# One block for the first stage and the heads, a scale for each weight part, positions on 8 by 128 tokens, and loads placed by need

## The chip, the cores and the metric

One Trainium2 chip, all 8 cores. Each core computes every second block of 64 rows of one of four sequences, with no exchange between cores. The metric is the device time in microseconds of the slowest core.

## The reference

What is computed is one layer of a small language model on tokens `x` of shape (4, 1024):

```python
pos = j - last_sep + 2              # token 4 is a separator; 1 behind the first pad token
h = take(weights, pos)              # table rows, (4, 1024, 256) float32
h = h + attention(layernorm(h))     # 16 heads of 64; k and v from a latent of 128 columns
h = h + ffn(layernorm(h))
# attention: latent = x @ w_kv_down; k, v = split(latent @ w_kv_up); q = x @ w_q
#            softmax(causal(q k^T / 8)) v, then @ w_out
# ffn: h = x @ (ternary(w_fc) * scale).T + gate * (x @ v.T @ fast_b.T @ u.T)
#      out = relu(h)^2 @ (ternary(w_proj) * scale).T
```

`w_kv_down` is 256x128, `w_kv_up` 128x2048 (its first half gives k, its second half v), `w_q` 256x1024. All of them are float32 and are used as pairs of float16, a high part and the rest, each part scaled by a power of two that is taken from the largest absolute value of the matrix.

## The kernel before, in words

The program of a core consists of three blocks, and the engines meet at the end of each.

**First block.** VectorE turns the 1024 tokens, laid out twice on 2 partitions, into marked places (`found`, L305) and scans them (`last_found`, L307). TensorE transposes the result into 8 columns, and VectorE forms `pos_idx` (L310 to L319), for which it needs `start_b`, a 4-byte value spread over 128 partitions by a DMA of ScalarE's queue. GpSimd then issues 8 gathers of 128 table rows each into `emb` (L269). SyncE's queue has in the meantime asked for `u`, `fast_b`, the whole of `w_kv_up` (`wkvu_f`) and the whole of `w_q` (`wq_f`), ScalarE's for `v`, `w_kv_down` (`wkvd_f`) and `gate`.

VectorE takes the largest values of all three matrices (L324), in order, and only then, with one transpose and one matmul on TensorE (L478, L480), the scales `winv` of all three. The rows of `emb` are worked on in two groups g of four tiles. For each group VectorE forms `statistics` (L332 to L337), ScalarE the root, VectorE `norm_scales` (L343 to L354, of which L354 normalises two tiles and ScalarE's L426 the other two). TensorE transposes (L504), ScalarE and VectorE split the result into `xT` high (L434) and low (L362), TensorE multiplies by `w_kv_down` (`latent`, L491), and the split of that gives `latT` (L439, L367). VectorE also sums the rows of `w_proj` (L404) in this block. SyncE asks for `w_proj`, `resid`, `w_out` and `w_fc` once all gathered rows are there.

**Second block.** It runs in slots s from -4 to 17, one head to a slot. In the three slots before -1 TensorE makes k and q of the first two pairs of heads and the first v (`jobs_of`), ScalarE and VectorE split each result, and SyncE lays the parts out by DMA (`lay_out`, L710 to L716). Slot -2 begins with the first row maxima of a head (TensorE L1087, VectorE L1017). GpSimd begins this block with memsets (L730 to L748), among them one of 4096 elements on one partition of `k2` (L734, 'k' in the rows). VectorE copies `alive_col` into `v_hi` (L1002). From slot 0 on ScalarE forms exponentials (L832) and, in named slots, the signs of `w_proj` and `w_fc` (L841, L849). VectorE sums the rows of `w_fc` in slots 1 and 2 and takes the maxima of `w_out` in slots 4 and 6.

**Third block.** It holds the rest of the output projection, the second layer norm (from L1352) and the feed-forward part.

Each engine runs its own list in the order written, and waits on semaphores. A DMA queue starts its transfers in the order in which they were asked for.

## Time and profile before

| | us |
|---|---|
| median of 3 runs | 239.44 (239.17 to 240.65) |
| profiled execution | 240.68 |
| its span (core 0, the slowest) | 238.3 |
| spans of cores 0 to 7 | 238.3, 228.2, 234.7, 228.2, 227.8, 238.1, 226.1, 226.8 |
| busy of the span on core 0: TensorE, VectorE, ScalarE, GpSimd | 75%, 68%, 55%, 46% |

The span goes from a core's first instruction to its last. Times in the rows are in microseconds from the start of that core's span, and durations are in microseconds where a timeline shows them.

### The profile page before, as it was taken

What the parts mean: (1) busy time and instruction counts of PE and PEld (TensorE: products, weight loads), DVE (VectorE), ACT (ScalarE), POOL (GpSimd) and SP (SyncE); (2) the same over time, 40 slices, a digit from 0 to 9 for tenths busy, and PEclk for the clock granted to TensorE, in tenths of its full rate; (3) what the DMA queues carried; (4) which work ended last, traced back from release to release, by engine and by line L of the source; (5) the groups of instructions that cost most, each with busy time, mean ns of one, the idle gap of its engine ahead of it and who ended that gap; (6) DMA issues with size and microseconds to landing.
All of it is one profiled execution on the core that took longest, in us unless ns stands there. A gap on an engine that the chain in (4) does not pass through costs nothing. (4 is left out here: it accounts for less than half of the span.)

```text
span 238.3 us, 5377 instructions; the slowest of 8 cores (226.1 to 238.3 us)
## 1 busy us (share of the span) xinstructions
PE 178.4 (75%) x2079; PEld 128.0 (54%) x2079; DVE 162.9 (68%) x379; ACT 131.0 (55%) x238; POOL 110.5 (46%) x144
## 2 busy tenths in 40 slices
PE   0110136547869999999999999996986988968781
PEld 0110023113336767777677676785774877836561
DVE  5231698774997898888987677778982423585455
ACT  2002074425378897878777787774385434155560
POOL 5470300080036667666557666584499610034450
PEclk9999999999999999999999999999799599999999
DMA  4899299024553324433244224422000000000002
GB/s 72 244 162 73 60 232 335 5 44 98 123 127 73 85 57 101 101 69 73 63 102 95 63 61 88 99 57 49 0 3 0 3 0 3 0 0 3 0 3 89
DMA packets 13773, 17.37 MB, mean 73 GB/s; under 512 B 3362, under 2 KB 9778, under 8 KB 13620
## 3 DMA queue, kind: packets, MB, share of 16 engines
q1 hardware_dynamic: 12772, 15.83, 28.3%
q0 software_dynamic: 384, 1.05, 4.8%
q8 instruction: 17, 0.28, 0.5%
q10 hardware_dynamic: 592, 0.15, 0.3%
q14 instruction: 8, 0.07, 0.1%
HBM read 6.51 MB, written 0.52 MB: 30 GB/s over the span
## 5 line engine op out<-in xcount | busy, mean ns | idle before, releaser
L756 POOL TENSOR_TENSOR prob_lo<-prob 128x448 f16<-128x448 f32 (+1 forms) x80 | 76.3, 956 | 56.4 <-ACT prob L832 53.8
L832 ACT ACTIVATE prob<-ps,coef 128x448 f32<-128x448 f32 (+1 forms) x80 | 58.5, 734 | 30.3 <-PE ps L1074 29.9
L1118 PE MATMUL ps<-v_hi,prob 128*128 128x65 f16 x320 | 40.0, 197 | 2.1 <-POOL prob_lo L756 2.1
L1119 PE MATMUL ps<-v_lo,prob 128*128 128x64 f16 x320 | 40.0, 196 | 0.0
L1071 PE MATMUL ps<-q,k 128*128 128x512 f16 (+7 forms) x128 | 35.5, 295 | 1.6 <-DMA q<-max_row 1.6
L1074 PE MATMUL ps<-q,k 65*128 65x512 f16 (+7 forms) x128 | 36.4, 296 | 0.0
L1118 PEld LDWEIGHTS ps<-v_hi,prob 128*128 128x128 bf16 x320 | 31.3, 100 | 6.0 <-POOL prob_lo L756 1.5
L1119 PEld LDWEIGHTS ps<-v_lo,prob 128*128 128x128 bf16 x320 | 29.8, 101 | 8.1 <-issue 0.4
L1121 PE MATMUL ps<-v_hi,prob_lo 128*128 128x65 f16 x256 | 33.9, 196 | 0.0
L1087 PE MATMUL ps<-k,q 128*128 128x512 f16 (+1 forms) x96 | 30.7, 347 | 0.6 <-DVE row_max L1026 0.4
L1023 DVE CUSTOM_DVE_ANT_0 masked_scores<-ps,causal_f 128x512 bf16<-128x512 f32 x32 | 22.0, 688 | 9.4 <-PE ps L1087 9.3
L1073 PE MATMUL ps<-tri,ident_h 128*128 128x64 bf16 x128 | 25.1, 196 | 0.0
L1121 PEld LDWEIGHTS ps<-v_hi,prob_lo 128*128 128x128 f16 x256 | 24.5, 99 | 0.0
L1293 POOL TENSOR_TENSOR r_sq<-relu 128x256 f32<-128x256 f32 x16 | 9.9, 621 | 29.7 <-ACT relu L1332 28.6
L1026 DVE TENSOR_REDUCE row_max<-ps 128x1 f32<-128x512 f32 x32 | 21.8, 682 | 0.3 <-PE ps L1087 0.3
L1148 PE MATMUL ps<-latT,wkvu 128*128 128x512 f16 x48 | 14.8, 378 | 2.5 <-PEq L227 1.7
L1074 PEld LDWEIGHTS ps<-q,k 65*128 65x128 f16 x128 | 12.8, 100 | 5.8 <-issue 0.6
L1143 PE MATMUL ps<-xT,wq 128*128 128x512 f16 x48 | 12.6, 378 | 3.7 <-DVE k_pair L918 2.8
L1410 DVE TENSOR_TENSOR rT<-r_sq,rT 128x256 f16<-128x256 f32 x16 | 9.2, 592 | 8.2 <-ACT rT L1317 8.2
L1155 PE MATMUL ps<-wkvu,latT 128*128 128x256 f16 x84 | 13.7, 272 | 0.6 <-DVE v_lo L922 0.3
L1071 PEld LDWEIGHTS ps<-q,k 128*128 128x128 f16 x128 | 12.7, 100 | 2.3 <-issue 1.9
L1073 PEld LDWEIGHTS ps<-tri,ident_h 128*128 128x128 bf16 x128 | 12.8, 101 | 1.3
(219 smaller groups left out, 406.6 us busy)
## 6 DMA issues: line engine op xcount, KB each, us to landing
k<-k_pair SPq DMA_DIRECT2D x48, 128.0 KB, 2.4
q<-q_pair SPq DMA_DIRECT2D x48, 64.0 KB, 2.0
wkvu_f<-L_attn_w_kv_up SPq DMA_DIRECT2D x1, 1024.0 KB, 14.0
wq_f<-L_attn_w_q SPq DMA_DIRECT2D x1, 1024.0 KB, 22.3
wpr_f<-L_ffn_w_proj SPq DMA_DIRECT2D x1, 1024.0 KB, 8.7
wo_f<-L_attn_w_out SPq DMA_DIRECT2D x1, 1024.0 KB, 11.0
wfc_f<-L_ffn_w_fc SPq DMA_DIRECT2D x1, 1024.0 KB, 13.0
resid<-emb SPq DMA_DIRECT2D x2, 256.0 KB, 9.5
```

What stands on the lines that cost most here:

```text
L756: pool.tensor_tensor(prob_lo[:, h % 2, span], prob[:, h % 2, span], prob[:, h % 2, :].bitcast(BF16)[:, 2 * span.start + 1:2 * span.stop:2] ...
L832: act.activation(prob[:, h % 2, g_at[g]:g_at[g] + g_width[g]], ps[:, S_BANK + n % 2, 0:g_width[g]], ACT.Exp, bias=coef[:, 3:4], scale=coef ...
L1023: dve.tensor_tensor_reduce(masked_scores[:, :], bank, causal_f[:, :], 1.0, MASKED, ALU.add, ALU.max, best).then_inc(mx_red, 1)
L1026: dve.tensor_reduce(best, bank, AX_X, ALU.max).then_inc(mx_red, 1)
L1071: pe.matmul(dst, k1[:, r, keys], q1[:, r, qs], start=True, stop=False)
L1073: pe.matmul(dst[:, 0:BLK], ident_h[:, :], tri[:, :], start=False, stop=False)
L1074: ins = pe.matmul(dst, k2[0:HD + 1, r, keys], q2[0:HD + 1, r, qs], start=False, stop=True)
L1087: ins = pe.matmul(bank[:, o:o + w], q1[:, r, P * t:P * (t + 1)], k1[:, r, key:key + w], start=(m == 0), stop=(not shared))
L1118: pe.matmul(dst, p_hi, v_hi[:, par, kt, a, :], start=(kt == 0), stop=False)
L1119: pe.matmul(dst[:, 0:HD], p_hi, v_lo[:, par, kt, a, :], start=False, stop=False)
L1121: pe.matmul(dst, prob_lo[:, e, o:end], v_hi[:, par, kt, a, :], start=False, stop=False)
L1148: ins = pe.matmul(bank, wkvu[:, wl, P * p:P * (p + 1)], latT[:, xl, BANK * half:BANK * (half + 1)], start=(m == 0), stop=(m == 2))
```

## The change

The first two blocks become one, so the first stage and the heads are in the same lists and no engine waits for the others between them.

- **Positions.** The tokens lie on 8 partitions of 128. VectorE marks separators and pads in two operations, scans each, and TensorE transposes the scans and hands the ends of the 8 rows to all partitions. Two scans of 8 elements carry them on.
- **Scales.** The weights are five parts with a scale each: KVD (`w_kv_down`), WK and WV (the halves of `w_kv_up`), WQ0 and WQ1 (the halves of `w_q`). `weight_top` takes the maximum of a part and lays it on a diagonal, `weight_share` is a 128x128 matmul with ones, `weight_scale` reduces the result and makes `winv` in five operations. KVD and WK are done ahead of the statistics, WQ0 within the second group, WV and WQ1 in slots -4 and -3.
- **Loads.** SyncE asks for the tokens and WK at once, for WQ0 when the first gathered tile is there, for WV and WQ1 when the fourth is, for `resid`, `fast_b`, `v`, `gate` and `u` when the eighth is. `w_proj`, `w_fc` and `w_out` follow in slots -1, 1 and 3. ScalarE's queue holds `w_kv_down` and, behind it, `start_b`.
- **GpSimd.** The masks are made ahead of the gathers. The copies and all the memsets of the second block follow right behind the gathers.
- **Weight work in the slots.** Row sums of `w_proj` go to slots 0 and 1, of `w_fc` to 4 and 5, the signs to slots 2 to 5 and 6 to 13, the maxima of `w_out` to 8 and 10. The product of `fast_b` and `v` is a job ('fbv') of slot -1.
- **Memory.** `emb` and `xn` lie in `yT`, the float32 of `w_kv_up` in `wfc_f`, and the signs of `w_proj` in `wo_s`.

```diff
+            def weight_share(pe, m):
+                n = turn(m)
+                pe.wait_ge(diag_ready, n + 1)
...
+                pe.matmul(ps[:, SHARE_BANK[m], 0:P], ones[:, :], top_diag[:, n % 2, :], start=True,
+                          stop=True).then_inc(top_shared, 1)
...
                 @block.sync
...
+                    sp.dma_start(tok_i[:, :], tokens.rearrange("o (t p) -> (o t) p", p=P)).then_inc(tokens_in, 16)
+                    sp.dma_start(wkvu_f[:, 0:NH * HD], w_kvu[:, 0:NH * HD]).then_inc(w_in[WK], 16)
...
+                    sp.wait_ge(rows_in[0], 16)
+                    sp.dma_start(wq_f[:, :, 0:QW], wq_of[:, :, 0:QW]).then_inc(w_in[WQ0], 16)
+                    for i in range(1, 4):
+                        sp.wait_ge(rows_in[i], 16)
+                    sp.dma_start(wkvu_f[:, NH * HD:], w_kvu[:, NH * HD:]).then_inc(w_in[WV], 16)
+                    sp.dma_start(wq_f[:, :, QW:], wq_of[:, :, QW:]).then_inc(w_in[WQ1], 16)
+                    for i in range(4, KT):
+                        sp.wait_ge(rows_in[i], 16)
...
                     for s in SLOTS:
+                        if s == -1:
+                            sp.dma_start(wpr_f[:, :, :], w_proj.rearrange("(k p) n -> p k n", p=P)).then_inc(wpr_in, 16)
+                        if s == 1:
+                            sp.wait_ge(w_lo, turn(WV) + 1)
+                            sp.dma_start(wfc_f[:, :, :], w_fc.rearrange("(k p) n -> p k n", p=P)).then_inc(wfc_in, 16)
+                        if s == 3:
+                            sp.dma_start(wo_f[:, :, :], w_out.rearrange("(k p) n -> p k n", p=P)).then_inc(wo_in, 16)
...
                 @block.scalar
...
-                    act.dma_start(start_b[:, :], start.rearrange("(a b) -> a b", b=1).broadcast_to([P, 1])) \
-                        .then_inc(start_in, 16)
-                    act.dma_start(v_f[:, :], v).then_inc(small_in, 16)
                     act.dma_start(wkvd_f[:, :, :], w_kvd.rearrange("(k p) n -> p k n", p=P)).then_inc(w_in[KVD], 16)
+                    act.dma_start(start_b[:, :], start.rearrange("(a b) -> a b", b=1).broadcast_to([P, 1])) \
+                        .then_inc(start_in, 16)
...
+                    weight_high(act, KVD)
+                    weight_high(act, WK)
                     root(0)
+                    normalise_x(0)
                     x_high(0)
                     root(1)
+                    normalise_x(1)
                     lat_high(0)
+                    weight_high(act, WQ0)
                     x_high(1)
                     lat_high(1)
...
                 @block.vector
...
+                    def weight_top(m):
...
+                        next_(dve.tensor_reduce(top[:, m:m + 1], w, AX_X if m in (WK, WV) else AX_XY, ALU.max,
+                                                apply_absolute_value=True))
...
+                        dve.tensor_scalar(top_diag[:, n % 2, :], ident[:, :], top[:, m:m + 1], None,
+                                          ALU.mult).then_inc(diag_ready, 1)
...
+                    def weight_scale(m):
...
+                        next_(dve.tensor_reduce(p2, ps[:, SHARE_BANK[m], 0:P], AX_X, ALU.max))
+                        next_(dve.tensor_single_scalar(p2.bitcast(I32), p2.bitcast(I32), EXP_BITS, ALU.bitwise_and))
+                        next_(dve.tensor_scalar(p2, p2, 2.0 ** -30, None, ALU.max))
+                        next_(dve.reciprocal(winv[:, m:m + 1], p2))
+                        dve.tensor_scalar(winv[:, m:m + 1], winv[:, m:m + 1], W_TOP, None,
+                                          ALU.mult).then_inc(winv_ready, 1)
...
+                        if s == -3:
+                            weight_scale(WV)
+                            weight_scale(WQ1)
                         if s == -1:
-                            weight_low(dve, len(MATRICES) - 1)
+                            weight_low(dve, WQ1)
...
                         if s == SLOTS[0]:
-                            row_scales(dve, then, PR_ROWS, HID, scaled_rows)
+                            weight_top(WV)
+                            weight_top(WQ1)
+                        if s == SLOTS[0] + 1:
+                            weight_low(dve, WV)
+                            values_begun()
+                            coefficients()
...
                 @block.tensor
...
                         latent(g)
+                        if g == 0:
+                            weight_share(pe, WQ0)
...
+                        if s == SLOTS[0] + 1:
+                            pe.wait_ge(lat_lo, 2)
+                            weight_share(pe, WV)
+                            weight_share(pe, WQ1)
```

The first piece of the order is GpSimd's around the gathers, before and, in the second fence, now (`emb` lies in `yT` now).

```order
L269 DMA emb<-L_tok_weights,pos_idx 128x256 x8
L279 AFFINE_SELECT causal_f<-causal_f 64x192 x2
L283 AFFINE_SELECT tri_f<-tri_f 128x64
L286 CAST tri<-tri_f 128x64
L287 CAST causal<-causal_f 128x192
L288 CAST ident_h<-ident 128x128
L289 TENSOR_SCALAR half_ident<-ident 128x128
L227 UNCONDITIONAL_BRANCH
L728 UNCONDITIONAL_BRANCH
L730 MEMSET v_hi 128x64
L732 MEMSET row_max 128x16
L734 MEMSET k 1x4096
```

```order
L510 DMA yT<-L_tok_weights,pos_idx 128x256 x8
L514 MEMSET v_hi 128x64
L516 CAST tri<-tri_f 128x64
L517 CAST causal<-causal_f 128x192
L518 CAST ident_h<-ident 128x128
L519 TENSOR_SCALAR half_ident<-ident 128x128
L520 MEMSET row_max 128x16
L522 MEMSET k 1x4096
L524 MEMSET prob 128x2x4x64
L526 MEMSET prob_lo 128x2x4x64
L536 MEMSET u_parts 128x1024
```

The memset of `k` stood behind the end of the first block, and now it stands eight small operations behind the gathers with no wait on another engine ahead of it.

The second piece is VectorE's, now, from the second group's normalisation to the first maxima (L806 normalises, L731 to L745 are `weight_top` and `weight_scale`, L819 the low part of the latent, L884 and L880 those of k and q).

```order
L806 TENSOR_SCALAR yT<-yT,mv,rstd 128x256 x2
L731 TENSOR_REDUCE top<-wq_f 128x1
L735 TENSOR_SCALAR top_diag<-ident,top 128x128
L819 SCALAR_TENSOR_TENSOR latT<-ps,latT 128x512
L741 TENSOR_REDUCE pow<-ps 128x1
L742 TENSOR_SCALAR pow<-pow 128x1
L743 TENSOR_SCALAR pow<-pow 128x1
L744 RECIPROCAL winv<-pow 128x1
L745 TENSOR_SCALAR winv<-winv 128x1
L814 TENSOR_TENSOR xT<-ps,xT 128x512 x2
L224 SCALAR_TENSOR_TENSOR wq<-wq_f,winv,wq 128x2x512
L819 SCALAR_TENSOR_TENSOR latT<-ps,latT 128x512
```

Before, no weight maximum stood between the normalisation of the second group and its latent.

The third piece is TensorE's from the first transposes to the first maxima, before and now (L231 is `weight_share`; L1071, L1060, L1179, L1171, L1189 and L1115 are L504, L491, L1148, L1143, L1155 and L1087 of before).

```order
L504 MATMUL ps<-ident,xn 128x128 x8
L491 MATMUL ps<-xT,wkvd 128x512 x6
L227 UNCONDITIONAL_BRANCH
L1052 UNCONDITIONAL_BRANCH
L1148 MATMUL ps<-latT,wkvu 128x512 x6
L1143 MATMUL ps<-xT,wq 128x512 x6
L1148 MATMUL ps<-latT,wkvu 128x512 x6
L1143 MATMUL ps<-xT,wq 128x512 x6
L1155 MATMUL ps<-wkvu,lat_v 128x256 x3
L1087 MATMUL ps<-k,q 128x256 x2
```

```order
L1060 MATMUL ps<-xT,wkvd 128x512 x6
L231 MATMUL ps<-top_diag,ones 128x128
L1071 MATMUL ps<-ident,yT 128x128 x8
L1060 MATMUL ps<-xT,wkvd 128x512 x6
L1179 MATMUL ps<-latT,wkvu 128x512 x6
L1171 MATMUL ps<-xT,wq 128x512 x6
L231 MATMUL ps<-top_diag,ones 128x128 x2
L1179 MATMUL ps<-latT,wkvu 128x512 x6
L1171 MATMUL ps<-xT,wq 128x512 x6
L1189 MATMUL ps<-wkvu,lat_v 128x256 x3
L1115 MATMUL ps<-k,q 128x256 x2
```

The share of WQ0 stands ahead of the second group's transposes, and the shares of WV and WQ1 ahead of the second pair's k.

## Rows read from the trace of the kernel before

**Rows 1.** Cores: span and mean granted TensorE clock.

```profile
core 0: 238.3 us, clock 0.978
```

**Rows 2.** Timeline, VectorE, first row maxima on cores 0, 1, 5: start, duration, operation.

```profile
59.61 0.68 DVE L1017 TENSOR_REDUCE row_max<-ps 128x2 f32<-128x512 f32 x1
...
49.77 0.68 DVE L1017 TENSOR_REDUCE row_max<-ps 128x2 f32<-128x512 f32 x1
...
60.49 0.68 DVE L1017 TENSOR_REDUCE row_max<-ps 128x2 f32<-128x512 f32 x1
```

**Rows 3.** DMA issues on core 0: count, KB each, us from issue to landing.

```profile
wq_f<-L_attn_w_q SPq DMA_DIRECT2D x1, 1024.0 KB, 22.3
...
wkvd_f<-L_attn_w_kv_down ACTq DMA_DIRECT2D x1, 128.0 KB, 11.8
...
start_b<-start ACTq DMA_DIRECT2D x1, 0.5 KB, 4.7
...
gate_b<-L_ffn_gate ACTq DMA_DIRECT2D x1, 0.5 KB, 14.4
```

**Rows 4.** DMA issues on core 1.

```profile
start_b<-start ACTq DMA_DIRECT2D x1, 0.5 KB, 2.8
...
gate_b<-L_ffn_gate ACTq DMA_DIRECT2D x1, 0.5 KB, 8.3
```

**Rows 5.** Timeline of core 0, positions and gathers.

```profile
3.92 2.28 DVE L307 TENSOR_TENSOR_SCAN last_found<-found 2x1024 f32<-2x1024 f32 x1
...
7.90 0.17 DVE L319 TENSOR_SCALAR pos_idx<-back 128x8 uint32<-128x8 f32 x1
8.36 1.17 POOL L269 DMA_INDIRECT emb<-L_tok_weights,pos_idx  x1 [4.32 <-DVE pos_idx L319]
...
17.35 0.95 POOL L269 DMA_INDIRECT emb<-L_tok_weights,pos_idx  x1 [0.30 <-issue]
```

**Rows 6.** Timeline of core 1: gathers, fourth and eighth tile, GpSimd beside VectorE.

```profile
8.15 1.17 POOL L269 DMA_INDIRECT emb<-L_tok_weights,pos_idx  x1 [4.32 <-DVE pos_idx L319]
...
19.29 0.43 DVE L332 BATCH_NORM_STATS2 stats<-emb 128x6 f32<-128x256 f32 x1 [1.09 <-DMA emb<-L_tok_weights,pos_idx]
...
25.85 0.43 DVE L332 BATCH_NORM_STATS2 stats<-emb 128x6 f32<-128x256 f32 x1 [0.61 <-DMA emb<-L_tok_weights,pos_idx]
...
26.14 0.82 POOL L279 TENSOR_SCALAR_AFFINE_SELECT causal_f<-causal_f 64x192 f32<-64x192 f32 x2 [8.32 <-DMA emb<-L_tok_weights,pos_idx]
...
26.72 0.27 DVE L337 TENSOR_SCALAR var<-mv 128x4 f32<-128x4 f32 x1
```

**Rows 7.** Timeline of core 0, start of the second block, GpSimd and VectorE.

```profile
48.09 0.39 POOL L730 MEMSET v_hi<- 128x64 f16 x1 [19.21 <-POOLq L227]
...
48.70 3.50 POOL L734 MEMSET k<- 1x4096 f16 x1
49.35 2.91 DVE L1002 CAST v_hi<-alive_col 128x4 f16<-128x4 f32 x2
...
53.20 0.95 POOL L748 MEMSET u_parts<- 128x1024 bf16 x1
...
54.52 0.69 DVE L914 SCALAR_TENSOR_TENSOR q_pair<-ps,q_pair 128x512 f16<-128x512 f32 x1 [2.26 <-ACT q_pair L802]
```

**Rows 8.** Timeline of core 0, first stage behind the gathers.

```profile
28.67 1.39 DVE L332 BATCH_NORM_STATS2 stats<-emb 128x6 f32<-128x256 f32 x4
...
32.27 0.73 DVE L354 TENSOR_SCALAR xn<-emb,mv,rstd 128x256 f32<-128x256 f32 x2
...
38.82 1.09 ACT L426 ACTIVATE xn<-emb,minus_mean,rstd 128x256 f32<-128x256 f32 x2 [2.06 <-DVE minus_mean L349]
...
42.94 0.69 DVE L362 TENSOR_TENSOR xT<-ps,xT 128x512 f16<-128x512 f32 x1 [0.16 <-ACT xT L434]
...
47.12 0.69 DVE L367 SCALAR_TENSOR_TENSOR latT<-ps,latT 128x512 f16<-128x512 f32 x1 [0.96 <-ACT latT L439]
```

**Rows 9.** Instructions on `wo_f` on core 0: durations in ns, minimum, median, maximum.

```profile
L981 DVE TENSOR_REDUCE wo_parts<-wo_f x2: 1208/1208/1209, 101.7 to 116.9; 128x1 f32<-128x1024 f32 x2
```

681 lines of the change are left out of this document (342 added, 339 removed).

## The prediction

> **What bounds the kernel now.** I read the list of cores first, since the metric is the slowest core. Core 0 has 238.3 us [rows 1], core 5 has 238.1, and five others lie between 226.1 and 228.2 (the table above). The timelines show where they part. The first row maximum begins at 59.61 us on core 0 and at 60.49 on core 5, but at 49.77 on core 1 [rows 2]. What follows takes 238.3 - 59.6 = 178.7 us on core 0 and 228.2 - 49.8 = 178.4 on core 1. So everything behind the first maxima costs the same everywhere, and the 10 us are lost before. The DMA issues show where. On core 0 `wq_f` lands 22.3 us after its issue and `wkvd_f` 11.8 [rows 3], and no scale exists until all three matrices have been read. So on core 0 the statistics of the gathered rows only begin at 28.67 [rows 8], while on core 1 the fourth tile is read at 19.29 and the eighth at 25.85 [rows 6].
>
> The change therefore has two jobs: to free the slow cores of the wait for `wq_f`, and not to give the time back before the first maxima. I go through the path up to that row. From there I add 178.7.
>
> **Positions: no gain, and a new order on ScalarE's queue.** Marking and scanning 1024 elements (2.28 us for the scan, [rows 5]) becomes work on 128, some 0.5 us for each step. But the end of that scan at 6.20 hid `start_b`, which landed at 0.72 + 4.7 = 5.4 on core 0. Now `start_b` stands behind `w_kv_down`. Nothing shows it there. The lower bound is its old delay of 2.8 [rows 4] from the later issue at about 1.3, so 4.1. The upper bound is `gate_b`, of the same size and right behind `w_kv_down`: 14.4 on core 0 [rows 3] and 8.3 on core 1 [rows 4], so 9.6 to 15.7. `gate_b` had 2 MB of other loads beside it, and `start_b` now has 0.5 MB, so I take a value near the lower bound, 6.3. Behind it stand four short operations, two scans and four more, about 1.8 us, so `pos_idx` is out at 8.1, where it was (7.90 + 0.17, [rows 5]).
>
> **Gathers.** GpSimd issues them from 8.4 to 18.3, as before (8.36 to 17.35 + 0.95, [rows 5]). On core 1, which moved `wq_f` beside them, the fourth was read 11.1 us and the eighth 17.7 us after the first issue [rows 6]. With WQ0, WV and WQ1 beside them I take the same, 19.5 and 26.1.
>
> **GpSimd's memsets now fall on the statistics.** Behind the last gather stand the memset of `v_hi` (0.39 us, [rows 7]), four copies (1.3 together) and one short memset, so the memset of `k` (3.50 us, [rows 7]) runs from about 20.3 to 23.8 and the last of its companions ends at about 25.8, as it ended 5.5 us after the long one's start before (48.70 to 53.20 + 0.95). What that does to VectorE stands in the rows. A copy of 4 columns, begun at 49.35, lasted 2.91 us, until the memset was over [rows 7], and a `tensor_scalar` of 4 columns (`var`) begun during GpSimd's mask operation ended with it, at 26.99 beside 26.96 [rows 6]. The first group's statistics are done at about 19.5 + 0.4 + 0.4 = 20.3. Then comes `var`, and 1.1 us behind it another `tensor_scalar` of 4 columns. One or the other is held until 23.8. If it is the second, the chain goes on at 23.8 and the first group is normalised at 25.1. If it is the first, root and scales are still to come and the shorter memsets get in between, so 26.2. I take 25.7.
>
> The Trainium skill, SBUF — State Buffer, section "Who interferes with whom", says that a `tensor_scalar` or cast in a mode that uses two ports is fully blocked by a GpSimd instruction, and one outside such a mode with a single SBUF input is not. By this the normalisation (0.73 for two of 256 columns, no double rate) could slip past the memsets while the copy cannot; the copy's 2.91 us agrees with it. It speaks against this change, and if it spared `var` too, the sum would be that of the second rival.
>
> **The rest of the first stage.** From the normalisation to the low part of xT of a group it took (42.94 + 0.69) - (38.82 + 1.09) = 3.7 us [rows 8], so that part of group 0 is done at 29.4. In the new lists the second group's statistics stand behind it. By then the eighth tile has been there for 3 us, so the gathers no longer decide. Statistics, root and scales take 3.0 us (28.67 to 32.27 is 3.6, with 0.6 of weight scales in it, [rows 8]), so its scales are ready at 32.4. From there to the low part of the latent before: 47.81 - 38.82 = 9.0 us [rows 8]. Now WQ0 stands in that path. VectorE normalises (0.7), takes its maximum (1.2, [rows 9]) and the diagonal (0.25); the low latent of group 0 (0.69) and the five operations of the scale (1.1) follow. ScalarE makes WQ0 high (1.1) ahead of x_high(1), and TensorE has the share ahead of the transposes. So x_high(1) begins at 32.4 + 0.7 + 1.2 + 0.25 + 0.7 + 1.1 + 1.1 = 37.5, and x_high, x_low, six matmuls and the two parts of the latent add 1.8 + 2.7 + 1.3 = 5.8. The latent is whole at 43.3 against 47.8, a gain of 4.5 on core 0.
>
> **From the latent to the first maxima.** Before this took 59.6 - 47.8 = 11.8 us, 2.9 of it the copies held by the memset [rows 2, 7, 8]. q of the first pair was split at 54.52 + 0.69 = 55.2, and 4.4 us later the maxima began. Now the held copies fall away, and the first k product need not wait for the whole latent (0.8). That gives 3.7. Against it: VectorE's maxima of WV and WQ1 with their diagonals, which TensorE waits for ahead of the second pair's k (3.0), the two shares (0.5), two scales between the lows of slot -3 (2.2), WV's low part (1.3), and the masked latent with copies and coefficients (0.7 of 1.3, the rest beside the first products). Together 7.7, of which about 0.6 lies beside TensorE's work. So 11.8 - 3.7 + 7.1 = 15.2, and the first maximum begins at 43.3 + 15.2 = 58.5, against 59.61.
>
> **The slots.** I cost them at nothing. The row sums of `w_proj` add two reductions of 1.2 us [rows 9] in slots 0 and 1, but slots 1 and 2 lose those of `w_fc`, and ScalarE's signs leave slots 0 and 1. What covers them is TensorE, busy without a gap from slot 1 on; without that cover they cost up to 1 us. The three loads that now share SyncE's queue with `lay_out` are asked for a slot or more before the parts behind them are needed.
>
> **Sum.** 58.5 + 178.7 = 237.2 us of span, 1.1 less than 238.3. The profiled execution had 240.68, so it would have 239.6. The median shown, 239.44, becomes **238.3 us**. No core has a large lead left: the others, which were at 226 to 228, come to about the same. With a measurement that tells 1% from no change (237.0 and 241.8 are the limits), this is no change.
>
> **The rivals.**
>
> *`start_b` comes late (slower).* If the small transfer behind `w_kv_down` behaves like `gate_b` did, it lands at 10 to 12 on the slowest core. Everything from the gathers on is a chain from `pos_idx`, so each microsecond beyond 6.3 is one on the end. At 11 it gives 238.3 + 4.7 = 243.0. It decides from about 9.8, where the end passes 241.8. For it speaks that `wkvd_f` itself landed at 13.4 on core 0; against it, that three quarters of the early loads are gone. The Trainium skill, DMA: Bandwidth & Descriptors, "Queues, rings and completion order", says that a DMA engine takes turns between queue rows, packet by packet, and keeps order within a ring. By it `start_b` waits for the whole of `w_kv_down` but only for a packet of WK at a time, which is this rival in its mild form.
>
> *The holds do not bite (faster).* If the two small operations slip past the memset, group 0 is normalised at 21.9. Then the eighth tile at 26.1 decides: its scales are ready at 26.1 + 0.4 + 0.4 + 0.2 + 0.3 + 1.1 = 28.5, 3.9 us earlier than above. It gives 238.3 - 3.9 = 234.4. For it: only the copy was seen held by a memset, and the `var` of [rows 6] by another kind of operation. Against it: both were held to the very end.
>
> *More is given back in the slots.* TensorE idles for 4 us before the second pair's k and could come back at the lower of its two clock levels, and VectorE, full in slots -2 and -1, gets the row sums in slot 0. That gives 1 to 3 us more, 240.5.
>
> *No wait is removed.* WQ0 could land after 33. It is asked for at about 14 and has half the size of `wq_f`, so I give this no chance of its own.
>
> **How the numbers follow.** Forecast 0.50, `start_b` late 0.18, holds without effect 0.20, more given back 0.12. The forecast's own range is 236.3 to 240.3 (`start_b` a microsecond off, the normalisation at 25.1 or 26.2); a fifth of its chance and a little more, given the thin margin of 1.3 us to the limit, lies under 237.0. Faster by over 1%: 0.20 + 0.17 = 0.37. Slower by over 1%: 0.17 of `start_b` and 0.05 of the slots, 0.22. Within 1%: 0.41. The range reaches to 234.0 and 242.8, and leaves out half of the late `start_b` and what lies beyond the fast case.
>
> **What would show it.** `pos_idx` at 8.1 on the slowest core. `var` of group 0, or the `tensor_scalar` 1.1 us behind it, lasting up to 3.5 us and ending with GpSimd's memset of `k`. The latent whole at 43.3, TensorE's second k product behind both shares, the first maximum at 58.5, all within about 2 us on all cores, and 178.7 from there to the end. A `start_b` before 5 or after 9, or a `var` of 0.17 beside the memset, would prove it wrong.

## The result, and the profile after

The changed kernel takes 249.24 us (median of 10 runs, 248.4 to 259.65), beside 239.31 us for the kernel before on the same chip. The ratio is 1.0435, with a 95% interval of 1.0387 to 1.0483. That is slower by 4.4%, where I had forecast no change, and outside my range. Some executions are disturbed (in two of these ten, two neighbouring cores ran some 10 us longer than the rest), and the ratios, like the medians of the table below, leave them out.

The profiled execution took 250.03 us. Its slowest core is 6, the one that answers to [rows 1]; the clock is the granted one of TensorE:

```profile
core 6: 247.5 us, clock 0.964
core 7: 242.3 us, clock 0.970
```

The eight spans lie between 242.3 and 247.5, where before two stood near 238, one at 234.7 and five near 227. So the slow cores were not freed; all became slow. On core 6, in order of time, first VectorE (start, duration, operation, in brackets the idle time and what ended it), answering to [rows 5, 6]:

```profile
7.84 0.17 DVE L778 TENSOR_SCALAR pos_idx<-back 128x8 uint32<-128x8 f32 x1
21.92 0.43 DVE L784 BATCH_NORM_STATS2 stats<-yT 128x6 f32<-128x256 f32 x1 [2.48 <-DMA yT<-L_tok_weights,pos_idx]
22.79 0.48 DVE L789 TENSOR_SCALAR var<-mv 128x4 f32<-128x4 f32 x1
33.95 0.43 DVE L784 BATCH_NORM_STATS2 stats<-yT 128x6 f32<-128x256 f32 x1 [1.68 <-DMA yT<-L_tok_weights,pos_idx]
46.99 0.69 DVE L819 SCALAR_TENSOR_TENSOR latT<-ps,latT 128x512 f16<-128x512 f32 x1 [2.34 <-ACT latT L594]
64.91 0.69 DVE L1003 TENSOR_REDUCE row_max<-ps 128x2 f32<-128x512 f32 x1 [1.05 <-PE ps L1120]
```

The positions are on time, and the eighth tile is 8 us late: 33.95 against 25.85 [rows 6]. The latent is whole at 47.68 (core 0 before: 47.81 [rows 8]) and the first maximum begins at 64.91 (before: 59.61 [rows 2]). The first maxima of the heads follow each other at 5.2, 7.4 and 7.8 us here:

```profile
64.91 0.69 DVE L1003 TENSOR_REDUCE row_max<-ps 128x2 f32<-128x512 f32 x1 [1.05 <-PE ps L1120]
70.12 0.68 DVE L1003 TENSOR_REDUCE row_max<-ps 128x2 f32<-128x512 f32 x1
77.53 0.69 DVE L1003 TENSOR_REDUCE row_max<-ps 128x2 f32<-128x512 f32 x1 [1.85 <-PE ps L1120]
85.31 0.69 DVE L1003 TENSOR_REDUCE row_max<-ps 128x2 f32<-128x512 f32 x1 [0.36 <-PE ps L1120]
```

and at 4.3, 5.5 and 6.4 on core 0 of the kernel before:

```profile
59.61 0.68 DVE L1017 TENSOR_REDUCE row_max<-ps 128x2 f32<-128x512 f32 x1
63.88 0.68 DVE L1017 TENSOR_REDUCE row_max<-ps 128x2 f32<-128x512 f32 x1
69.36 0.69 DVE L1017 TENSOR_REDUCE row_max<-ps 128x2 f32<-128x512 f32 x1
75.73 0.69 DVE L1017 TENSOR_REDUCE row_max<-ps 128x2 f32<-128x512 f32 x1
```

So the 9.2 us of span split into -0.1 up to the latent, +5.4 from there to the first maximum (17.23 against 11.80), +4.3 in slots -2 to 0, and -0.4 in all the rest (162.2 against 162.6).

**Where the gathers lost their time.** Windows of 20 to 32 us on cores 6 and 7 (busy time of each engine, then TensorE's granted clock, the busy share of the 16 DMA engines, GB/s):

```profile
20.00:32.00 12.00, 4.60 (x14) 2.29 (x14) 6.65 (x20) 2.49 (x5) 5.16 (x4) 1.00 0.99 42
```

```profile
20.00:32.00 12.00, 4.68 (x14) 2.29 (x14) 10.07 (x27) 2.71 (x6) 4.71 (x4) 1.00 0.92 148
```

Core 6 keeps its DMA engines busy for 0.99 of the time and moves 42 GB/s. Its neighbour moves 148, with its WV and WQ1 among them. SyncE asks for `resid` at once when the eighth tile has landed (core 6, then core 7):

```profile
34.00 1.38 SPq L435 DMA_DIRECT2D resid<-yT  x2
```

```profile
26.20 1.38 SPq L435 DMA_DIRECT2D resid<-yT  x2
```

On cores 0 to 7 this row stands at 32.2, 28.8, 27.0, 30.9, 31.5, 26.8, 34.0 and 26.2: in each of the pairs 0 and 1, 2 and 3, 4 and 5, 6 and 7, one core is 3 to 8 us behind the other.

**TensorE's clock.** From 56 to 65 us core 6 was granted 0.69 and from 65 to 79 us 0.74 of full speed, that is the lower of the two levels (1.2 GHz) for half of the time and more. On core 0 before it was 1.00 from the start to 79 us. Core 6 after, and core 0 before in the last of these stretches:

```profile
48.00:56.00 8.00, 3.97 (x16) 1.57 (x15) 4.90 (x7) 1.43 (x3) 0.00 (x0) 0.96 0.45 99
56.00:65.00 9.00, 5.31 (x19) 2.12 (x18) 5.95 (x22) 3.86 (x5) 0.00 (x0) 0.69 0.56 161
65.00:79.00 14.00, 11.57 (x51) 5.39 (x50) 10.63 (x22) 5.86 (x10) 1.04 (x1) 0.74 0.38 84
```

```profile
65.00:79.00 14.00, 12.06 (x110) 7.30 (x108) 12.13 (x26) 11.01 (x19) 6.75 (x7) 1.00 0.49 104
```

Ahead of it TensorE had idled behind the maxima of WV and WQ1, and in it it waited again, for the masked latent that stands behind WV's low part (its rows on core 6; the first is the six q products of the first pair):

```profile
49.13 1.46 PE L1171 MATMUL ps<-xT,wq 128*128 128x512 f16 x6 [0.17 <-issue]
53.54 0.46 PE L231 MATMUL ps<-top_diag,ones 128*128 128x128 f32 x2 [2.95 <-DVE top_diag L735]
54.90 0.49 PE L231 MATMUL ps<-top_diag,ones 128*128 128x128 f32 x2 [0.90 <-DVE top_diag L735]
55.22 2.65 PE L1179 MATMUL ps<-latT,wkvu 128*128 128x512 f16 x6
58.09 1.76 PE L1171 MATMUL ps<-xT,wq 128*128 128x512 f16 x6 [0.22 <-DVE k_pair L884]
63.33 0.80 PE L1189 MATMUL ps<-wkvu,lat_v 128*128 128x256 f16 x3 [3.47 <-DVE lat_v L974]
```

### The profile page after: what moved, and what is told of

Its sections match the earlier page's. It is cut to its first block and busy times, and to the rows that moved or that the text cites. A ratio compares the mean times of both kernels' runs of the same rounds, so it can differ in the third digit from the quotient of the medians.

```text
span 247.5 us, 5413 instructions; the slowest of 8 cores (242.3 to 247.5 us)
## 1 busy us (share of the span) xinstructions
PE 183.7 (74%) x2081; PEld 128.6 (52%) x2081; DVE 166.2 (67%) x410; ACT 131.0 (53%) x237; POOL 110.2 (45%) x147
## 5 line engine op out<-in xcount | busy, mean ns | idle before, releaser
L674 ACT ACTIVATE prob<-ps,coef,coef_q 128x448 f32<-128x448 f32 (+1 forms) x80 | 58.6, 734 | 32.0 <-PE ps L1100 31.4
L1146 PE MATMUL ps<-v_hi,prob 128*128 128x65 f16 x320 | 39.3, 195 | 2.1 <-POOL prob_lo L544 2.1
L1147 PE MATMUL ps<-v_lo,prob 128*128 128x64 f16 x320 | 39.3, 194 | 0.0
L1100 PE MATMUL ps<-q,k 65*128 65x512 f16 (+7 forms) x128 | 35.9, 292 | 0.0
L1115 PE MATMUL ps<-k,q 128*128 128x512 f16 (+1 forms) x96 | 31.9, 363 | 1.8 <-DVE row_max L1003 1.8
L1336 POOL TENSOR_TENSOR r_sq<-relu 128x256 f32<-128x256 f32 x16 | 9.9, 619 | 29.6 <-ACT relu L1375 28.6
L1179 PE MATMUL ps<-latT,wkvu 128*128 128x512 f16 x48 | 17.6, 447 | 2.0 <-DVE v_lo L888 1.5
L231 PE MATMUL ps<-top_diag,ones 128*128 128x128 f32 x10 | 3.3, 428 | 16.5 <-DVE top_diag L735 16.5
L1189 PE MATMUL ps<-wkvu,latT 128*128 128x256 f16 x84 | 15.0, 291 | 0.0
L1003 DVE TENSOR_REDUCE row_max<-ps 128x2 f32<-128x512 f32 x16 | 11.1, 691 | 5.3 <-PE ps L1120 5.3
L1115 PEld LDWEIGHTS ps<-k,q 128*128 128x128 f16 x96 | 9.6, 101 | 7.7 <-DVE row_max L1003 2.2
```

Of the source, the lines that this page charges most:

```text
L674: act.activation(prob[:, h % 2, g_at[g]:g_at[g] + g_width[g]], ps[:, S_BANK + n % 2, 0:g_width[g]], ACT.Exp, bias=coef[:, 3:4], scale=coef ...
L1100: ins = pe.matmul(dst, k2[0:HD + 1, r, keys], q2[0:HD + 1, r, qs], start=False, stop=True)
L1115: ins = pe.matmul(bank[:, o:o + w], q1[:, r, P * t:P * (t + 1)], k1[:, r, key:key + w], start=(m == 0), stop=(not shared))
L1146: pe.matmul(dst, p_hi, v_hi[:, par, kt, a, :], start=(kt == 0), stop=False)
L1147: pe.matmul(dst[:, 0:HD], p_hi, v_lo[:, par, kt, a, :], start=False, stop=False)
L1179: ins = pe.matmul(bank, wkvu[:, wl, P * p:P * (p + 1)], latT[:, xl, BANK * half:BANK * (half + 1)], start=(m == 0), stop=(m == 2))
```

## The experiments

Eighteen kernels ran. My theories were: A, the loads asked for beside the gathers slow them; B, GpSimd's memsets hold VectorE; C, the scale work of WV, WQ1 and WQ0 stands in the path; D, the 'fbv' job and the load of `w_proj` lengthen the slots. The table gives, for the kernels whose stages I compare, the range over the cores of one profiled execution of: the landing of the eighth tile, the latent whole, the first maximum. The other kernels stand in the text. Where the ratio is empty, none can be given. The ratios of x1 to x4 are not told apart from each other or from that of the changed kernel.

| kernel | tile 8 | latent | first max. | median us | ratio to before (95%) |
|---|---|---|---|---|---|
| before | 25.1-27.1 | 36.4-48.0 | 48.2-60.5 | 239.3 (all ten) | 1 |
| after | 26.2-34.0 | 43.4-47.7 | 60.0-64.9 | 249.1 | 1.0435 (1.0387-1.0483) |
| x1 | 25.5-27.7 | 43.6-45.1 | 60.2-63.4 | 247.5 | 1.037 (1.024-1.049) |
| x2 | 24.9-32.4 | 42.4-46.1 | 59.0-62.7 | 247.4 | 1.034 (1.022-1.047) |
| x3 | 23.9-33.7 | 43.3-47.4 | 60.5-65.8 | 247.3 | 1.033 (1.017-1.049) |
| x4 | 26.0-32.7 | 40.2-46.4 | 57.9-63.6 | 248.4 | 1.040 (1.022-1.058) |
| w1 | 23.9-34.8 | 42.7-48.5 | 59.3-66.5 | 251.4 | 1.043 (1.038-1.049) |
| y1 | 23.0-26.4 | 38.8-41.7 | 56.1-58.9 | 243.7 | |
| y2 (cores 2 to 7) | 22.7-25.8 | 38.3-41.5 | 55.0-59.3 | 243.8 | |
| y3 | 22.5-26.3 | 37.7-39.5 | 47.4-49.2 | 235.2 | |
| z1 | 23.0-27.3 | 37.5-40.3 | 47.2-50.0 | 233.1 | 0.966 (0.957-0.974) |
| z2 | 25.1-27.1 | 39.5-42.1 | 49.2-51.8 | 233.3 | 0.968 (0.962-0.974) |
| z3 | 24.1-29.0 | 37.5-41.9 | 47.2-51.6 | 232.8 | 0.966 (0.960-0.973) |
| b4 | 23.4-26.9 | 35.9-41.6 | 48.1-53.5 | 231.4 | 0.976 (0.955-0.996) |

### One edit each to the changed kernel

**x1_loads_first**

```diff
-                    sp.wait_ge(rows_in[0], 16)
                     sp.dma_start(wq_f[:, :, 0:QW], wq_of[:, :, 0:QW]).then_inc(w_in[WQ0], 16)
-                    for i in range(1, 4):
-                        sp.wait_ge(rows_in[i], 16)
                     sp.dma_start(wkvu_f[:, NH * HD:], w_kvu[:, NH * HD:]).then_inc(w_in[WV], 16)
                     sp.dma_start(wq_f[:, :, QW:], wq_of[:, :, QW:]).then_inc(w_in[WQ1], 16)
+                    sp.wait_ge(rows_in[0], 16)
+                    for i in range(1, 4):
+                        sp.wait_ge(rows_in[i], 16)
```

> The changed kernel with one edit: SyncE asks for the query half WQ0, for WV and for WQ1 right behind WK at the start, and waits for no gathered tile before them. Theory A (loads that run beside the gathers slow the gathers, by their bytes in flight between 11 and 34 us): the bytes are then mostly gone before the gathers need the engines, as in the kernel before, where the 8th tile came at 25.9 us on core 1; the 8th tile comes at 26 to 27 us instead of 29.7 to 34, the latent is whole at 39 to 42, and the time falls by 5 to 7 us, to 242 to 244. Theory B (the gathers are slow for what GpSimd does beside them, the order of the loads does not matter): the 8th tile stays at 30 or later and the time at 249. A rival within A: on some cores the loads land so late (22 us and later in the kernel before) that VectorE waits for WQ0 after group 1; then those cores gain less than 3 us.

The tile came as A said, on all eight cores, though the positions came at 8.3 to 11.2 us, up to some 3 us later than before. The latent (39 to 42 expected) and the time (242 to 244 expected) did not. Core 4 shows why (GpSimd's memset of `k`, then VectorE):

```profile
21.63 3.50 POOL L522 MEMSET k<- 1x4096 f16 x1
...
21.60 4.30 DVE L806 TENSOR_SCALAR yT<-yT,mv,rstd 128x256 f32<-128x256 f32 x2
...
29.25 1.40 DVE L784 BATCH_NORM_STATS2 stats<-yT 128x6 f32<-128x256 f32 x4
```

The normalisation of two tiles, 0.73 us elsewhere, took 4.30, and tile 8, landed at 25.89, was read at 29.25. No core escaped: the memset held the normalisation on cores 0 and 4, `var` on 1, 3 and 7 (2.53 to 2.83 us), and the second `tensor_scalar` of 4 columns on 2, 5 and 6 (3.28). One wait went and the next took its place: A is true of the tile, and alone it gives no gain that can be told apart.

**x2_loads_after**

```diff
                     for i in range(1, 4):
                         sp.wait_ge(rows_in[i], 16)
+                    for i in range(4, KT):
+                        sp.wait_ge(rows_in[i], 16)
                     sp.dma_start(wkvu_f[:, NH * HD:], w_kvu[:, NH * HD:]).then_inc(w_in[WV], 16)
...
-                    for i in range(4, KT):
-                        sp.wait_ge(rows_in[i], 16)
```

> The changed kernel with one edit: WV and WQ1 are asked for behind the 8th gathered tile instead of behind the 4th; WQ0 stays behind the first. Theory A: tiles 5 to 8 then share the engines with nothing but the end of WQ0, and come at the pace of the kernel before (1.6 us each): the 8th at 27 to 28 us, the latent 4 to 5 us earlier than in the changed kernel. WV and WQ1 land at about 36 to 40, before VectorE takes their maxima at 46 to 48. Time 243 to 245. Theory B: no change, 249.

A miss in the time (247.4, with 243 to 245 expected), and half a miss in the tile: it came at 25 us on the even cores and at 30 to 32 on the odd ones. The loads of WV and WQ1 among a core's own gathers were not all of it. WQ0 was still beside the gathers, and the neighbour that had finished loaded beside those of the other; which of the two it was this run does not show.

**x3_fbv_slot1**

```diff
-                if s == -1:
+                if s == 1:
                     jobs.append(("fbv", 0, 0))
```

> The changed kernel with one edit: the small product of v and fast_b goes from slot -1 to slot 1, behind the value jobs there. Theory: of the about 4 us that are lost behind the first maxima, the part in slot -1 comes from this job, since its copy on ScalarE stands ahead of the first exponential, whose table (1.28 us) is loaded only behind it, and TensorE idles 1.5 us meanwhile and falls to its lower clock. The interval from the third to the fourth group of first maxima falls from 7.8 to 8.6 us back to 6.4, and the time by 1.5 to 2.5 us, to 247. Rival: the load of w_proj or the late values are what lengthens these slots; then the time stays within 0.5 us.

The slots show it. Core 7 has intervals of 5.04, 5.47 and 6.56 between the first maxima where core 6 of the changed kernel has 5.2, 7.4 and 7.8; the fourth grew from 6.82 to 7.67. The first interval did not fall, so the job is not what lengthens that one (the clock is, as told below). What stood in the way of the others is in ScalarE's rows of the changed kernel, core 6, and below them of core 0 of the kernel before:

```profile
73.75 0.47 ACT L623 ACTIVATE fbv_f<-ps,gate_b 128x256 f32<-128x256 f32 x1 [1.54 <-PE ps L1194]
74.24 1.28 ACT L674 ACT_TABLE_LOAD   x1
75.53 0.78 ACT L674 ACTIVATE prob<-ps,coef,coef_q 128x512 f32<-128x512 f32 x1
```

```profile
66.00 1.28 ACT L832 ACT_TABLE_LOAD   x1
68.47 0.78 ACT L832 ACTIVATE prob<-ps,coef 128x512 f32<-128x512 f32 x1 [1.19 <-PE ps L1074]
```

Before, the table was loaded at 66.00, in an idle stretch ahead of the first exponential at 68.47. Now it is loaded behind a copy that waits for TensorE, and nearly all of its 1.28 us lie in the path: the scores of that exponential were ready at 74.28 (TensorE's 73.90 + 0.38). The time, 247.3, is the 247 that I expected, but its interval overlaps that of the changed kernel.

**x4_fills_late**

```diff
+                    pool.wait_ge(xT_lo, 3)
                     pool.wait_ge(floor_set, 1)
                     pool.memset(k2[HD:HD + 1, :, :], ONE_ROW)
```

> The changed kernel with one edit: GpSimd waits for the first x_low of group 1 before it fills k2 (3.5 us), the gaps of prob and prob_lo, and u_parts. Theory (holds): group 0 is normalised up to 3 us earlier on cores where the fill lies over its chain, but the 8th tile decides, so the latent is whole at the same time within 0.5 us and the time stays within 1 us of 249. Rival B: the fills on GpSimd slow its own gathers; then the 8th tile comes 2 us or more earlier and the time falls by as much.

The time stayed, as the theory of holds had it. Cores 1, 3 and 4, whose tile 8 came by 26.7, had the latent whole at 40.2 to 41.4, the others at 43.7 to 46.4. Late tile and hold are two causes at one place, and each hides the other.

**w1_wproj_alone** moves the load of `w_proj` from slot -1 to behind `resid`.

> The changed kernel with one edit: w_proj is asked for in the first stage, behind the first rows of resid, instead of in slot -1. In x3, with w_proj still in slot -1, the intervals between first maxima in slots -1 and 0 were already those of the kernel before within 0.2 us, so the load should cost the changed kernel under 1 us: 248 to 249. A fall of 2 us or more would put a part of the time lost behind the first maxima down to this load.

251.4 us where 248 to 249 was expected, ratio 1.043 (1.038 to 1.049) against 1.0435: no gain.

**y4_loads_last** asks for WQ0, WV and WQ1 behind the eighth tile.

> The changed kernel with one edit: WQ0, WV and WQ1 are all asked for behind the 8th gathered tile. In the changed kernel and in x2, x3 and x4 the 8th tile came at 24 to 29 us on one core of each pair (0 and 1, 2 and 3, 4 and 5, 6 and 7) and at 30 to 34 on the other. Theory P (the two cores of a pair share what their transfers go through, and loads that one has in flight take from the other's gathers): with no load in flight before a core's own gathers are over, tile 8 comes at 25 to 27 us on all eight cores. If it is still 30 or more on one core of each pair, the loads are not the cause of the difference within a pair. The time itself says nothing here, since WQ0 then lands late: the latent is whole at 41 to 43 and the first query product waits for WQ0.

The odd cores had tile 8 at 23.4 to 23.6, the even at 27.5 to 28.9, though WQ0, WV and WQ1 were asked for only behind each core's own gathers. The loads of the odd cores began at 23.4, but the even cores were behind before that (`var` of the first group at 19.9 to 20.6 against 17.6 to 17.7). So these loads are not the only reason for the difference in a pair. The time was 246.8 (one run).

**p1_last_fills_late** is y4 with x4's edit.

> y4_loads_last with one more edit: the fills of GpSimd behind x_low of group 1. In y4 the gathers ran with no load beside them, and still the 8th tile came at 23.4 to 23.6 us on the odd cores and at 27.5 to 28.9 on the even. If the fills (on GpSimd from 18.2 us) are the cause of this, all eight come at 23 to 25 now. If not, one core of each pair stays 4 us behind, and the cause lies in the gathers of the two cores of a pair.

One core of the first three pairs is still 3 to 6 us behind (29.6 and 23.6, 23.4 and 28.0, 25.8 and 29.2). GpSimd's fills are not the cause. On cores 6 and 7 both had tile 8 only at 41, which is the 260 us of this run.

### Edits together

**y1_loads_fills**: x1's edit, `start_b` ahead of `w_kv_down`, and the fills behind the whole latent (`pool.wait_ge(lat_lo, 2)`).

> The changed kernel with three edits together: all four halves are asked for at the start (as in x1_loads_first), ScalarE's queue asks for start_b ahead of wkvd_f (in x1 the positions came up to 3 us late behind it), and GpSimd fills k2, the gaps and u_parts only behind the whole latent. In x1 the 8th tile had landed at 25.5 to 27.7 us on all cores, but a fill held VectorE's write of xn of group 0 for 4.30 us, and VectorE took tile 8 only at 28.9 to 30.7. If both were the causes of the late latent, it is now whole at 39.5 to 41 us on every core (in x4 the cores whose tiles came early had it at 39.5), and the time falls to 242 to 244. If the order of x_low of group 0 ahead of the statistics of group 1 is what costs, the latent stays at 42 or later.

The latent is whole at 38.8 to 41.7 and the time 243.7, as expected and some 4 us under x1. The loads and the fills together do what neither did alone; how much of it is the earlier `start_b`, the third edit, this run does not separate.

**y2_fbv_early** is y1 with the 'fbv' job in slot -2.

> y1_loads_fills with one more edit: the small product of v and fast_b goes to slot -2, which has two jobs only, ahead of the table load of the exponential. In x3 it went to slot 1: the interval from the second to the third first maximum fell from 7.2 to 5.5 us, and that behind slot 0 rose from 6.8 to 7.7. Here it should cost in no slot: 2 to 3 us less than y1, 239.5 to 241.5. If slot -2 is as full as slot 1, 1 us less than y1.

243.8 us, nothing under y1: a miss, as slot -2 was no free place. The first interval rose from 4.3 to 5.2 in y1 to 6.9 to 7.7 us, and the second fell only to 6.1 to 6.6. (On cores 0 and 1 of the profiled execution the gathers ran at half pace, so the table leaves them out.)

**y3_scales_early**: y2 with all scales in the first stage. The cut shows VectorE's list; the shares on TensorE and the high parts on ScalarE move with it, and the scale work of slots -4 and -3 is gone.

```diff
                     weight_top(KVD)
-                    weight_scale(KVD)
                     weight_top(WK)
+                    weight_scale(KVD)
+                    weight_top(WQ0)
                     weight_scale(WK)
                     weight_low(dve, KVD)
+                    weight_top(WV)
+                    weight_scale(WQ0)
+                    weight_scale(WV)
                     statistics(0)
...
                     norm_scales(1)
-                    weight_top(WQ0)
                     lat_low(0)
-                    weight_scale(WQ0)
+                    weight_top(WQ1)
                     x_low(1)
                     weight_low(dve, WQ0)
+                    weight_scale(WQ1)
                     lat_low(1)
+                    weight_low(dve, WV)
```

> y2_fbv_early with all scales taken in the first stage: the largest elements, shares and scales of WK, WQ0 and WV while VectorE would wait for tiles 1 to 4, those of WQ1 around the second group; the first-stage path behind tile 8 no longer holds the scale of WQ0, and slots -4 and -3 hold no scale work. By the path of the kernel before on its cores 1 and 3 (tile 8 at 25.9, latent 36.0, first maximum 49.8) the latent is whole at 36 to 37.5 and the first maximum comes at 48 to 50.5; with 178 to 180 us behind it the time is 229 to 232, faster than both kernels. If the time behind the first maximum, or the lower clock of TensorE, is what the scale work costs instead, the time stays above 235.

235.2 us, 8 less than y2 and under the medians of both kernels (that it is faster than the kernel before is shown by z1, one edit further), though 3 over what I expected. The first maxima came where I expected them, at 47.4 to 49.2. What is over lies behind them: 184.6 us on core 4 and 177.9 on core 0. On core 4 the latent is whole at 39.53 and the first maximum begins 9.7 us later; in y2 core 4 needed 55.55 - 38.29 = 17.3 for the same way:

```profile
38.84 0.69 DVE L818 SCALAR_TENSOR_TENSOR latT<-ps,latT 128x512 f16<-128x512 f32 x1 [1.37 <-ACT latT L593]
...
49.23 0.69 DVE L1004 TENSOR_REDUCE row_max<-ps 128x2 f32<-128x512 f32 x1 [0.38 <-PE ps L1119]
```

The clock went with it. The granted clock of core 4 was 1.00 from 39 to 50 us here, and 0.83 from 38 to 56 in y2:

```profile
39.00:50.00 11.00, 6.71 (x36) 2.99 (x36) 7.35 (x17) 5.06 (x8) 5.39 (x4) 1.00 0.42 92
```

```profile
38.00:56.00 18.00, 10.16 (x36) 4.06 (x36) 11.49 (x30) 5.66 (x8) 5.39 (x4) 0.83 0.47 125
```

This shows C: the scale work stood in the path, and with it the lower clock. How much of the 7.6 us is VectorE's work and how much the clock, these runs don't separate.

**z1_wproj_early**: y3 with w1's edit.

> y3_scales_early with one edit: w_proj is asked for in the first stage, behind the first rows of resid, instead of in slot -1. In y3 the interval from the second to the third first maximum was 5.5 us on cores 0 and 6 and 6.2 to 8.8 on the others, and on core 4, the slowest, TensorE waited 3.71 us there for a laid-out k that stands on the queue behind w_proj (1 MB). If the load is the cause, this interval is 5.5 to 6 us on all cores and the time falls by 2 to 3 us, to 232.5 to 233.5. If it is not, the interval keeps its spread and the time stays at 235.

The second interval was 5.5 us on six cores and 6.3 and 6.6 on two, and the largest of y3, 8.76 on core 4, was gone. The edit that did nothing to the changed kernel goes with 2.2 us less by the medians once the path is short (233.1 against 235.2, on two chips, so the size is uncertain). What it removed is in y3's rows: TensorE had waited for a laid-out k on the queue behind `w_proj` (core 4):

```profile
60.97 0.58 PE L1096 MATMUL ps<-q,k 128*128 128x512 f16 x1 [3.71 <-DMA k<-k_pair]
```

**z2_fbv_first_stage** makes the product of `v` and `fast_b` in the first stage, with its three small loads at the start of ScalarE's queue.

> z1 with one more edit: the product of v and fast_b is made in the first stage, between the transposes and the latent of group 0, and its three small loads are asked for by ScalarE's queue at the start. In y3 the job in slot -2 made the first interval 5.68 us, against 4.27 in the kernel before. Expected: that interval at 4.3, 1.2 to 1.5 us less than z1. If the small loads delay start_b or wkvd_f, or their landing holds TensorE ahead of the latent, the gain is lost.

The intervals are now 4.29, 5.47 and 6.47, those of core 0 of the kernel before within 0.1, but the time is that of z1: the last clause of the expectation came true. The first group's `var` came at 20.8 to 23.4 us instead of 18.9 to 21.6, and the latent is 2 us later.

**z3_stats_first** puts `statistics(1)` ahead of `x_low(0)`.

> z2 with one more edit: VectorE takes the statistics of group 1 ahead of x_low of group 0, and the low part of WK behind the scales of group 1. In y3 the 8th tile had landed at 22.5 to 26.3 us but VectorE took it at 25.0 to 26.9, behind x_low of group 0. Expected: the latent 1 to 1.5 us earlier than in z2 and the time as much less. On cores whose 8th tile lands at 26 us x_low of group 0 now waits for it, and the gain is nothing there.

232.8 us against 233.3, within the interval. On cores with an early tile the latent gains (37.5), on core 5, tile 8 at 29.0, nothing (41.9).

**p2_gathers_alone** (one run) issues y3's gathers only when all four halves have landed.

> y3_scales_early with one edit: GpSimd issues the gathers only when WK, WQ0, WV and WQ1 have landed, so that no load of this core is beside them. In y3 the loads were in flight from 1 to about 14 us and the gathers from 6, and the 8th tile landed at 22.5 to 26.3. If loads and gathers only share the bandwidth, the loads now land at 10 to 12 us on all cores and the gathers take 14 to 16 us from there, as pure gathers do (8th tile at 25 to 28). If the two cores of a pair disturb each other in gathers even without loads, one of each pair is 3 to 4 us behind its neighbour, as in y4.

First issue at 13.6 to 14.5 and tile 8 at 29.1 to 30.4 on seven cores: 15 to 16 us for pure gathers, and here no difference within a pair (core 7 began and ended 2 to 3 us later). So y4's difference is not one that gathers always have. Its cause stays open.

### Edits to the kernel before

**b1_halves**

```diff
-                    sp.dma_start(wkvu_f[:, :], w_kvu).then_inc(w_in[KVU], 16)
...
+                    for half in range(2):
+                        cols = slice(NH * HD * half, NH * HD * (half + 1))
+                        sp.dma_start(wkvu_f[:, cols], w_kvu[:, cols]).then_inc(w_in[KVU], 16)
+                        cols = slice(NH * HD // 2 * half, NH * HD // 2 * (half + 1))
+                        sp.dma_start(wq_f[:, :, cols], wq_of[:, :, cols]).then_inc(w_in[WQ], 16)
```

> The kernel before with one edit: w_kvu and w_q are asked for in four pieces of 512 KB, a half of each in turn, as the change and x1 do, instead of two of 1 MB; VectorE still waits for both halves. In the kernel before w_q lands at 25 us on cores 0, 2 and 5, one of a pair each, and at 10 on the others, and the late cores set the time. Theory H (the size and order of the pieces is what makes them late): it lands by 16 us on all cores, the first maxima come at 48 to 51 on all, and the time is 230. Theory Q (a load of the hardware queue that is not over when the gathers begin ends only with the gathers, in whatever pieces): one core of most pairs still has the last piece at 20 us or later, and the time stays at 237 to 240.

In the profiled execution seven cores had their first maximum at 47.8 to 51.1, and core 4 at 57.0. (On the cores where `w_q` was not late VectorE had it at about 13 us before, not at 10 as I wrote.) So one core was late where before there were three: neither theory as I had put it. The four executions took 234.4 to 239.3 and those of the kernel before beside them mostly 236.5 to 241.5, too few to tell a difference.

**b2_u_late** and **b3_u_second_block** take `u` (64 KB) from its place ahead of `w_kv_up`. b2 asks for it behind all other loads of the first block, b3 at the start of the second.

> The kernel before with one edit: u (64 KB in 1024 packets of 64 bytes), which stands ahead of w_kvu on SyncE's queue, is asked for behind the gathers, as the change does. Theory Q: the loads are then over 1 to 2 us earlier, and w_q lands before the gathers take the engines on more cores: 230 to 235 us, with fewer late cores. If the 64-byte packets cost nothing, the late cores stay and the time is 239.

> The kernel before with one edit: u is asked for at the start of the second block instead of ahead of w_kvu. In b2 w_q had landed by about 14 us on all cores and the latent was whole at 35 to 41, but u, asked for behind 3 MB of other loads, held the end of the first block until 44 us, and the first maxima came at 51 to 58. Without that hold they come where cores 1, 3 and 4 of the kernel before had them, at 48 to 51, and the time is 229 to 232. If b2's early landings were chance, one or more cores have w_q late again and the time is 235 or more.

In b2 `w_q` took 11.0 to 12.2 us from issue to landing on the six cores that have a figure for it, against 22.3 [rows 3] and more, but my edit had put a hold at the end of the first block; its ratio was 0.997 (0.991 to 1.002), where 230 to 235 us was expected. In b3 six cores had spans of 224.4 to 229.2, with the first maximum at 47.0 to 51.1. Cores 6 and 7 had tile 8 at 39.4, moving 34 GB/s from 16 to 26 us. That execution took 242.8; the fastest took 232.7, and no ratio can be given.

**b4_u_and_halves** is both.

> b3 with w_kvu and w_q in four pieces of 512 KB as in b1. If both edits take the late landings away for the same reason (the loads are over before the gathers take the engines), it is no faster than b3: 229 to 232, with fewer late cores in single executions.

231.4 us, as expected, ratio 0.976 (0.955 to 0.996): faster, by an amount that the interval leaves open. VectorE's maximum of `w_q` on core 0 before, and on core 7, the latest, of b4:

```profile
25.03 2.29 DVE L324 TENSOR_REDUCE top<-wq_f 128x1 f32<-128x2048 f32 x1 [6.44 <-DMA wq_f<-L_attn_w_q]
```

```profile
19.60 2.29 DVE L328 TENSOR_REDUCE top<-wq_f 128x1 f32<-128x2048 f32 x1 [3.21 <-DMA wq_f<-L_attn_w_q]
```

The kernel before was bound by the landing of `w_q`, as the prediction read it, and two small edits take most of the delay away, without joining blocks or splitting scales.

## Why the prediction was wrong, by its own steps

**The reading of what bounds the kernel** held: b4 changes only how `w_kv_up`, `w_q` and `u` are loaded, and gains 2.4% (0.4 to 4.5).

**Positions.** On the slowest core 7.84 + 0.17, as said (8.1). On six cores `pos_idx` came at 9.3 to 10.1, since `start_b` behind `w_kv_down` landed late (6.9 us on core 5 against 2.8 to 5.0). The late `start_b` was a rival, and it came in part, on cores that did not decide. The order within the queue is not the whole of it: on core 5 `w_kv_down` landed at 0.72 + 2.9 = 3.6 us and `start_b` at 1.18 + 6.9 = 8.1, and in x2 and y4 the same order gave 4.7 to 5.4 from issue to landing. The Trainium skill, DMA: Bandwidth & Descriptors, "Queues, rings and completion order", has order kept within a ring and turns taken between queues, packet by packet, which I had called the mild form. The 4.5 us between the two landings are not explained by that rule, and their cause stays open.

**Gathers: the step that failed first.** I took 19.5 and 26.1 from core 1 of the kernel before, "with WQ0, WV and WQ1 beside them I take the same". But there the loads had been asked for at 2.7 us, ahead of the gathers, and from 16 us on the gathers had the engines to themselves. Asked for in the midst of them they cost the slower core of a pair 3 to 8 us: 33.95. x1 and y1 put it back to 23 to 28. But this step alone does not make the forecast wrong. On core 7 the tile came at 26.2 and the latent was whole at 43.39, as forecast, and its span was still 242.3 us, 5.1 over the 237.2: 1.4 from the latent to the first maximum and 3.6 behind it. The Trainium skill, HBM Reference, "Specifications (TRN2)", says that the two cores of a domain share its bandwidth. The pairs agree with that sentence; but the two cores moved 42 + 148 = 190 GB/s together, while cores 0 and 1 before moved 255 and 278 beside each other from 8 to 12 us, so it is not the plain sum of bytes that binds.

**Memsets.** The hold is real (the memset of `k` stands six small operations behind the gathers, not eight): 3.18 us on a `tensor_scalar` of 4 columns on core 5 (the second of the two that I named), 4.30 on the normalisation in x1. On core 6 the fourth tile was so late that only 0.3 us were left of it. I had named the possibility that the normalisation slips past, since its 0.73 us show no double rate; it did not in x1, so the rate of an operation is no sign that a memset spares it. The Trainium skill, SBUF — State Buffer, "Who interferes with whom", lists `tensor_scalar` among the operations that can take the shared ports, and the 4.30 agree.

```profile
21.66 3.18 DVE L798 TENSOR_SCALAR tmp<-tmp 128x4 f32<-128x4 f32 x1
```

**The rest of the first stage.** On core 5, tile 8 at 26.8, the latent was whole at 44.4 against my 43.3, with the positions 1.7 us late. The mechanism was right there. The maximum and the scale of WQ0 cost what I had said: on core 6 the scales of group 1 were ready at 36.35 instead of 32.4, and from there it took 11.3 us (forecast 10.9).

**From the latent to the first maximum: mis-sized.** 17.2 us on cores 5 and 6 against 15.2. I had listed every operation of WV's and WQ1's scales, and y3 shows that moving them is worth 7.6. I had added VectorE's and TensorE's times but left TensorE's products at their old price: the six k products of the second pair took 2.65 us, against 1.46 for the six q products of the first pair, of the same shape. An estimate from the rows of core 6: the first three of these k products, which ScalarE waits for, cost 0.6 more (56.62 - 55.22 = 1.40 until ScalarE's copy begins, against 45.23 - 44.39 = 0.84 on core 4 of y3), the six q products behind them 0.3 (1.76 against 1.46), and the way from the first v product to the first maximum 0.7 (64.91 - 63.33 = 1.58, against 49.23 - 48.33 = 0.90 in y3, at the full clock). That is 1.6 of the 2.0.

**The slots: wrong.** "I cost them at nothing" missed 4.3 us. I checked that TensorE covers VectorE's extra work from slot 1 on, and did not ask what the 'fbv' job does to slots -2 to 0, where TensorE has no such cover, nor where the table load of the exponential goes. x3 shows that the second and third interval are the job's; moved to slot 1 it costs 0.85 us there. The first interval did not fall in x3 (4.9 to 5.2), and the cores of x1, which all run the same lists, show what it is: 4.29 us on cores 3, 4 and 5, and 5.22 on core 2. These are its windows on core 4 and on core 2:

```profile
60.50:64.80 4.30, 3.68 (x23) 1.76 (x21) 4.27 (x10) 1.32 (x3) 0.00 (x0) 1.00 0.44 95
```

```profile
61.20:66.40 5.20, 5.20 (x23) 2.47 (x21) 4.46 (x11) 1.35 (x3) 0.00 (x0) 0.61 0.52 114
```

TensorE is busy for 3.68 us at the full clock and for all 5.20 at 0.61. So the 0.9 us of slot -2 are the lower clock. The rival for the slots (1 to 3 us, chance 0.12) had the lower clock right and the row sums wrong: with them still in slots 0 and 1, x3 has 6.56 against 6.37 for the third interval.

In sum: 237.2 forecast + 4.4 (latent) + 2.0 (to the first maximum) + 3.9 (behind) = 247.5.

## What to carry to other kernels

Price an overlap from a row with the same order in time, not with the same parts: loads ahead of gathers and loads among them are two cases. When a fast core shows what the slow one could be, look first for the one wait between them; here two small moves in the loads (b4, ratio 0.976) gave about as much as the whole rebuilding at its best (z3, 0.966); the intervals overlap. And a small job put into a pipeline costs what it pushes aside: count the wait it adds and the table load behind it.
